# Node rows of a graph network: the second layer norm's scale and shift as a third TensorE product

## The edit

For node rows, `(a2 - mean) * g1 * rstd + be1 + x` is formed in another way. The standard deviation is written as a 97th column of `a2`; TensorE turns these rows, multiplies them by `w1z` (the centring matrix times `g1`, with `be1` as its last row), and VectorE multiplies the product in PSUM by `rstd` and adds `x`, which a second load from memory has put into `x1`. The four `scaled` operations and `add_be1` are gone for node rows. The steps per unit rise from 6 to 7. The edge layers keep the old form.

```diff
-END = NU + 6
+END = NU + 7
+        w1z = sb("w1z", [DA, D])
-                self.z = sb(name + "_z", [P, G, D])
+                self.z = sb(name + "_z", [P, G, D]) if name != "node" else None
+            def load_residual(u):
+                if u.within(NU):
+                    if (u - R).exists:
+                        sp.wait_ge(node.s_o.sem, node.s_o.upto(u - R))
+                    sp.dma_start(node.x1[:, u.slot], node_rows(x, u)).then_inc(node.x1_in[u.slot], 16)
...
# ScalarE, chain
-                if c is node and (t - 5).within(n):
-                    if (t - 7).exists:
-                        act.wait_ge(c.s_o.sem, c.s_o.upto(t - 7))
-                    relu_x1(c, 0, G, t - 5, t)
+                if c is node and (t - 4).within(n):
+                    copy_ut(0, DA, c.s_tp3, c.s_ut3, t - 4, 4)
                 if t.within(n):
                     ...
                     tanh(c.a1[:, t.slot, :, 0:D], k, c.rstd[0][:, w, 0:G], c.s_q1, c.s_a1, t)
+                if c is node and (t - 6).within(n):
+                    ...
+                    relu_x1(c, 0, G, t - 6, t)
                 if (t - 2).within(n):
-                    tanh(c.a2[:, (t - 2).slot], k + 1, ...)
+                    tanh(c.a2[:, (t - 2).slot], 0 if c is node else k + 1, ...)
# TensorE
+            def node_chain(t):
+                c, n, a1, a2 = node, NU, t - 2, t - 4
+                if t.within(n):
+                    ...
+                    turn(c.u[:, t.c % 2], 0, DA, c.s_tp1)
+                if a1.within(n):
+                    ...
+                    turn(c.a1[:, a1.slot, :, 0:DA], 1, DA, c.s_tp2)
+                if t.within(n):
+                    pe.wait_ge(c.s_ut1.sem, c.s_ut1.upto(t))
+                if a2.within(n):
+                    pe.wait_ge(c.s_a2_std.sem, c.s_a2_std.upto(a2))
+                    ...
+                    turn(c.a2[:, a2.slot], 0, DA, c.s_tp3)
+                if t.within(n):
+                    ...
+                    product(0, w0, c.s_q1)
+                if a2.within(n):
+                    pe.wait_ge(c.s_ut3.sem, c.s_ut3.upto(a2))
+                    ...
+                    product(1, w1z, c.s_q3, of=4)
+                if a1.within(n):
+                    pe.wait_ge(c.s_ut2.sem, c.s_ut2.upto(a1))
+                    if t.within(n):
+                        pe.wait_ge(c.s_a1.sem, c.s_a1.upto(t))
+                    ...
+                    product(0, w1n, c.s_q2, of=1)
# VectorE, rstds
                 for g in range(G):
-                    series(s, 1 + g)
-                    if beside:
-                        scaled(node, u, 1, G, w, g)
-                series(s, 5)
-                if (s - 2).within(NU):
-                    add_be1(node, s - 2)
+                    series(s, 2 + g)
+                    if rows:
+                        if g == 0:
+                            dve.wait_ge(node.x1_in[u.slot], node.x1_in.upto(u))
+                            dve.wait_ge(node.s_q3.sem, node.s_q3.upto(u))
+                        i = product_row(node, u, 1, 1, g)
+                        ...
+                    if held and g < G - 1:
+                        hold_link(k, G - 2 - g)
                 series(s, 6)
+            def product_row(c, u, q, b, g):
+                o = G if c is node else 0
+                return dve.scalar_tensor_tensor(out=c.x1[:, u.slot, g, :], in0=qv(q, g),
+                                                scalar=c.rstd[b][:, u.c % 2, o + g:o + g + 1], in1=c.x1[:, u.slot, g, :],
+                                                op0=ALU.mult, op1=ALU.add)
# VectorE, node_apply
+                if (t - 4).within(NU):
+                    dve.tensor_tensor(c.a2[:, (t - 4).slot, :, D], c.var[1][:, w, G:2 * G],
+                                      c.rstd[1][:, w, G:2 * G], ALU.mult).then_inc(c.s_a2_std.sem, 1)
-                u = t - S3 - 1
-                if u.within(EU):
-                    node_rows_and_hold(t, u, w)
-                elif (t - 4).within(NU):
-                    apply_x1(c, t - 4, 1, G, w)
```

More of the change, by code:

```diff
@@ L63 @@
 S3 = S2 + EU + 7
-END = NU + 6
+END = NU + 7
 END3 = EU + 4
-STATS = NU + 5
+STATS = NU + 6
 LNS = 2 * (2 * G + 3 * G)
@@ L274, in __init__ @@
                 self.a1 = ring(name + "_a1", DZ) if name != "e2" else None
-                self.a2 = ring(name + "_a2", D) if name != "e2" else edge.a1[:, :, :, 0:D]
+                self.a2 = ring(name + "_a2", DA if name == "node" else D) if name != "e2" else edge.a1
                 self.x1 = ring(name + "_x1") if name != "e2" else edge.x1
@@ L293, in __init__ @@
                 self.s_h = sem(name + "_h") if name != "e2" else s_rowin.again(1)
-                self.s_z = sem(name + "_z") if name != "e2" else s_cntin.again(1)
+                self.s_z = None if name == "node" else sem(name + "_z") if name != "e2" else s_cntin.again(1)
                 self.s_tp1, self.s_ut1, self.s_q1 = (sem(f"{name}_{k}") for k in ("tp1", "ut1", "q1"))
@@ L300, in __init__ @@
                     self.s_relu = sem(name + "_relu")
-                self.s_xb = sem(name + "_xb") if name != "e2" else s_falls.again(1)
+                self.s_xb = None if name == "node" else sem(name + "_xb") if name != "e2" else s_falls.again(1)
+                if name == "node":
+                    self.x1_in = ring_sems("node_x1_in")
+                    self.s_a2_std, self.s_tp3, self.s_ut3, self.s_q3 = (
+                        sem(f"node_{k}") for k in ("a2_std", "tp3", "ut3", "q3"))
                 if name != "edge":
@@ L337, in build @@
         hd3, sums3 = xd, sums
-        eg3, ab3, ex3, ln3 = node.z, node.h[:, 0], edge.z, node.h[:, 1]
+        eg3, ab3, ex3, ln3 = edge.u[:, 0, :, 0:D], node.h[:, 0], edge.z, node.h[:, 1]
         firsts, masked, masked2 = (msg[:, :, :].rearrange("p g d -> p (g d)")[:, k * P:(k + 1) * P]
@@ L358, in build @@
             "p (k t) -> p k t", k=4) for b in (zs2, zd2))
-        ut = sb("ut", [P, 4, P * G])
+        ut = sb("ut", [P, 5, P * G])
         part, first_row, diff = (ut[:, 1, k * P:(k + 1) * P] for k in range(3))
@@ L414, in build @@
         hs3_laid = zs2_laid.again((0, EU, 16 * G))
-        rows_in = ring_sems("hd3_got")
+        rows_in = sum_stored.again((0, EU, 16))
         back = e2.o_stored.again((0, EU + 1, 16))
@@ L419, in build @@
         in3_loaded = hd_stored.again((0, EU + 1, 16))
-        sum3_stored = sum_stored.again((0, EU, 16))
+        sum3_stored = rows_in.again((0, EU, 16))
         s_ix3, s_ixput3 = s_ix1.again(EU), s_now.again(2 * SEARCH)
@@ L461, in _ @@
                          (g0b[:, :], g0.partition_broadcast(P)), (be0b[:, :], be0.partition_broadcast(P)),
-                         (g1b[:, :], g1.partition_broadcast(P)), (be1b[:, :], be1.partition_broadcast(P))):
+                         (g1b[:, :], g1.partition_broadcast(P)), (be1b[:, :], be1.partition_broadcast(P)),
+                         (w1z[D:DA, :], be1.rearrange("(a d) -> a d", a=1))):
                 sp.dma_start(t, v).then_inc(s_w.sem, 16)
@@ L514, in load_node @@
                     if (u - R).exists:
-                        sp.wait_ge(node.s_xb.sem, node.s_xb.upto(u - R))
+                        sp.wait_ge(node.s_relu.sem, node.s_relu.upto(u - R))
                     sp.dma_start(node.x[:, u.slot], node_rows(x, u)).then_inc(node.loaded[u.slot], 16)
+            def load_residual(u):
[3 more added lines that the diff above has]
+                    sp.dma_start(node.x1[:, u.slot], node_rows(x, u)).then_inc(node.x1_in[u.slot], 16)
             def store_node(u):
@@ L608, in step @@
                 a, b, c = s - S1, s - S2, s - S3
-                store_node(s - 6)
+                load_residual(s - 4)
+                store_node(s - 7)
                 store(sum_tab[0], sums, sum_stored, a - 1, EU, s_sum, G)
@@ L868, in _, with copy_ut @@
         def _(act):
-            def copy_ut(k, n, before, ready, u):
+            def copy_ut(k, n, before, ready, u, to=None):
                 act.wait_ge(before.sem, before.upto(u))
-                nc.scalar.copy(ut[0:n, k, :], TPS[k][0:n, :]).then_inc(ready.sem, 1)
+                nc.scalar.copy(ut[0:n, k if to is None else to, :], TPS[k][0:n, :]).then_inc(ready.sem, 1)
             def tanh(to, k, scale, before, ready, u, n=G):
@@ L876, in tanh @@
                 for g in range(n):
-                    i = nc.scalar.activation(to[:, g, :], qv(k, g), ACT.Tanh, scale=scale[:, g:g + 1])
+                    i = nc.scalar.activation(to[:, g, 0:D], qv(k, g), ACT.Tanh, scale=scale[:, g:g + 1])
                 i.then_inc(ready.sem, 1)
@@ L926, in chain @@
                     tanh(c.a1[:, t.slot, :, 0:D], k, c.rstd[0][:, w, 0:G], c.s_q1, c.s_a1, t)
+                if c is node and (t - 6).within(n):
+                    if (t - 8).exists:
+                        act.wait_ge(c.s_o.sem, c.s_o.upto(t - 8))
+                    relu_x1(c, 0, G, t - 6, t)
                 if (t - 2).within(n):
-                    if (t - 2 - R).exists:
```

(103 more changed lines are left out.)

## The program it belongs to

```python
def _layer(h, src, dst, norm, n_nodes, W, b, g, be):
    h = h @ W
    msg = h[src] * norm[:, None]
    h = jax.ops.segment_sum(msg, dst, num_segments=n_nodes) + b
    h = jnp.tanh(h)
    mu = jnp.mean(h, axis=-1, keepdims=True)
    var = jnp.mean(jnp.square(h - mu), axis=-1, keepdims=True)
    h = (h - mu) * jax.lax.rsqrt(var + LN_EPS)
    return h * g + be
...
h = jnp.maximum(_layernorm(x, axis=-1), 0.0)
x = x + _L0_gnn_ref(h, ...)        # two _layer calls
h = jnp.maximum(_layernorm(x, axis=-1), 0.0)
x = x + _L1_gnn_ref(h, ...)        # node rows without edges: x + h
```

## Where the time went without the edit

| what | value |
|---|---|
| median of three runs | 2698.74 us |
| profiled execution | 2700.19 us, span 2698.4 us |
| VectorE busy | 2405.2 us, 89% |
| ScalarE busy | 1960.5 us, 73% |
| TensorE busy | 1927.9 us, 71% (weight loads 1616.7 us) |
| GpSimd busy | 1234.0 us, 46% |
| mean granted TensorE clock | 0.713 of full speed |
| `node_x` + `be1b` on VectorE (L1532) | about 0.55 us a step |
| `ut` copy on ScalarE (L872) | about 0.59 us each |

### Its profile

The page is one execution under the profiler, slowest core; times in us unless marked ns, Lnnn a source line. Parts: engine busy times, 40 slices in busy tenths (PEclk is TensorE's granted clock), DMA queues, the critical chain, the costliest instruction groups (busy, mean ns, idle before and its releaser), DMA issues.

```text
span 2698.4 us, 49663 instructions
## 1 busy us (share of the span) xinstructions
PE 1927.9 (71%) x9351; PEld 1616.7 (60%) x9351; DVE 2405.2 (89%) x10909; ACT 1960.5 (73%) x6192; POOL 1234.0 (46%) x1489
## 2 busy tenths in 40 slices
PE   3777588877887777676666666666777777589895
PEld 2776456555555555565555555556666666477674
DVE  6999889999999999899999999998999999666664
ACT  2888578888888888766666666667777777477775
POOL 0000176666666664044434434422565562066665
PEclk9878689999999999555555555555555555598987
DMA  5222133343434343233333333332555553266663
GB/s 167 87 89 92 37 97 108 113 122 113 124 111 125 113 120 107 83 112 122 122 119 121 122 121 116 122 98 87 163 153 157 158 154 108 79 166 163 164 159 90
DMA packets 413091, 322.48 MB, mean 120 GB/s; under 512 B 270482, under 2 KB 400301, under 8 KB 412801
## 3 DMA queue, kind: packets, MB, share of 16 engines
q1 hardware_dynamic: 381365, 288.58, 35.0%
q0 software_dynamic: 31584, 32.51, 5.7%
HBM read 182.14 MB, written 161.66 MB: 127 GB/s over the span
## 4 chain that ended last, share of the span: by engine, by line
DVE 33%; ACT 28%; PE 27%; issue 9%; DMA 1%; SPq 1%; DVEq 0%; POOL 0%; ACTq 0%; POOLq 0%
PE q L1028 14%; DVE bn_all L1450 7%; PE tp L1023 7%; ACT node_a L877 5%; ACT node_u L898 4%; ACT node_h L884 3%; ACT ut L872 3%; PE tp L1115 3%; DVE sums L1609 3%; DVE node_x L1559 2%; ACT edge_h L884 2%; ACT edge_a L877 2%; DVE edge_x L1559 2%; DVE e_u L1795 2%; PE q L1162 2%
## 5 line engine op out<-in xcount | busy, mean ns | idle before, releaser
L1028 PE MATMUL q<-w,ut 97*128 97x96 f32 x2354 | 457.5, 356 | 169.5 <-ACT ut L872 130.3
L872 ACT COPY ut<-tp 97x512 f32<-97x512 f32 (+1 forms) x590 | 336.8, 598 | 292.9 <-PE tp L1023 291.6
L1028 PEld LDWEIGHTS q<-w,ut 97*128 97x128 f32 x2354 | 399.8, 257 | 224.2 <-ACT ut L872 177.9
L1023 PE MATMUL tp<-ident,node_u 128*97 128x128 f32 x784 | 188.8, 383 | 421.9 <-ACT node_u L898 299.2
L877 ACT ACTIVATE node_a<-q,rstd_all 128x96 f32<-128x96 f32 x1568 | 395.4, 347 | 94.9 <-PE q L1028 94.2
L1023 PEld LDWEIGHTS tp<-ident,node_u 128*97 128x97 f32 x784 | 140.5, 233 | 480.8 <-ACT node_u L898 341.8
L1028 PE MATMUL q<-w1n,ut 97*128 97x96 f32 x1960 | 373.3, 355 | 1.8 <-ACT ut L872 1.8
L1028 PEld LDWEIGHTS q<-w1n,ut 97*128 97x128 f32 x1960 | 352.4, 269 | 3.1 <-ACT ut L872 3.1
L671 POOL DMA_INDIRECT zs<-z_dst,ixr x196 | 255.2, 1302 | 136.5 <-DMA zs<-z_src 69.3
L884 ACT ACTIVATE node_h<-node_x,node_nb,rstd_all 128x96 f32<-128x96 f32 x784 | 303.6, 468 | 6.8 <-DVE node_nb L1509 6.8
L671 POOL DMA_INDIRECT edge_x<-in_x_dram,ixr x196 | 256.9, 1311 | 89.2 <-issue 68.2
(11 more groups left out here) (287 smaller groups left out, 4554.4 us busy)
## 6 DMA issues: line engine op xcount, KB each, us to landing
node_x<-in_x_dram SPq DMA_DIRECT2D x196, 192.0 KB
out_dram<-node_o SPq DMA_DIRECT2D x196, 192.0 KB, 2.0
sum_tab<-sums SPq DMA_DIRECT2D x98, 192.0 KB, 1.9
hs<-h_src SPq DMA_DIRECT2D x98, 192.0 KB, 3.2
xd<-src_rows SPq DMA_DIRECT2D x25, 512.0 KB, 3.5
z_src<-edge_a SPq DMA_DIRECT2D x49, 196.0 KB, 2.6
z_dst<-ad SPq DMA_DIRECT2D x49, 196.0 KB, 2.7
zs<-z_src SPq DMA_DIRECT2D x49, 196.0 KB, 2.5
```

The source lines that it names most:

```text
L872: nc.scalar.copy(ut[0:n, k, :], TPS[k][0:n, :]).then_inc(ready.sem, 1)
L1023: i = pe.transpose(TPS[k][0:n, g * P:(g + 1) * P], rows[:, g, :], ident[:, :])
L1028: i = pe.matmul(qv(k, g), ut[0:w.shape[0], k, g * P:(g + 1) * P], w[:, :], start=True, stop=True)
```

## Measured

Slower: a run takes 9.5% more time than it did.

The kernel took 2959.51 us (median of four runs, 2956.76 to 2960.4) against 2701.38 us for the kernel before on the same chip: ratio 1.0952, 95% interval 1.0933 to 1.0971. It is slower by 258 us.

The account below looks back on a forecast made before the run. A loop of ScalarE and TensorE was taken to bound the late steps, with the clock deciding its length. Terms +90, +35 and perhaps -25 us sum to +100 us: 2800 us, 8 times in 10 between 2620 and 2940 us.

Parts of the forecast that it names:

- the loop of ScalarE and TensorE: Late steps near 2100 us: ReLU, TensorE's turns to its last product, then tanh close a 7.81 us step before VectorE does.
- The added turn and product lie on the ScalarE and TensorE loop: Late steps: a turn (about 1.1 us) and a product (about 1.9 us) lengthen 7.8 to 10.8 us at half clock.
- The clock decides: Late steps: 10.8 us at half clock, near 7.3 us at full clock; a mixed clock, near 9.2 us, was expected.
- +90 us: Some 65 late steps without a second edge layer, near 9.2 us each at a mixed clock, add 90 us.
- The mixed clock itself: Late steps: TensorE's clock expected between half and full, from 0.51 at 68% busy and 0.85 at 74% busy.
- Saving and longer chains cancel up to step 84: First 84 steps, clock already high: VectorE's saving and the longer chains about cancel, perhaps -25 us.
- +35 us beside the second edge layer: Some 50 steps with the second edge layer: +0.7 us each at a mixed clock, +35 us in all.

## Review

### Why the prediction was wrong

Forecast were 2800 us and a range to 2940; measured were 2959.5 us. The direction was right, and so was the loop of ScalarE and TensorE that was named for it. A second loop, through VectorE, was missed, and most sizes were wrong.

**The main cause of the loss.** ScalarE's list of a step, in its order and with its waits for TensorE, closed the step of the kernel before, and the change put a turn, a copy and a product into that list. With this work alone added to the kernel before, the time was 2918.0 us, 219 us more, and the late step 10.25 us, the changed kernel's 10.24 us. Steps 86 to 201 together took 1331.4 us with it and 1332.6 us in the changed kernel. With VectorE's relief alone, and nothing added to ScalarE and TensorE, the time was 2643.8 us, 55 us less. What VectorE was freed of is thus worth little, although it was the busiest engine at 89% of the span. The Trainium skill, "Perfetto Trace Analysis", section "Identifying the Most-Contended Engine", says to optimize the engine with the highest occupancy first. Here the trace disagrees: in the late steps VectorE was 97% busy, and 1.4 us less of busy time a step brought 0.07 us. The Trainium skill's next section there, "Optimization Strategy", says to find the gaps between slices on the engine so chosen and what blocks them. Done for ScalarE instead, whose gaps all end at TensorE in these steps, that reading gave the answer.

**The new order is slow by itself as well.** With the added turn, copy and product left out of the changed kernel, but `node_h` behind the first tanh and the second product in the first one's PSUM bank, the time was 3006.6 us in one run. With these two put back as well it was 2643.8 us. With `node_h` alone put back, and the added work kept, it was 3042.1 us. In the kernel before, `node_h` moved behind the first tanh and nothing else gave 3001.9 us. So neither part undone alone brings the time back: their prices overlap and can't be added up. Both kernels that have the order without the added work also ran the first edge layer at a lower clock (0.81 and 0.70) than the changed kernel (1.00), so their totals aren't the order's share of the 258 us. In their late steps, at 0.50, the order made 9.82 and 9.37 us of 7.80 us.

**The added turn and product lie on the ScalarE and TensorE loop, 10.8 us a late step at half clock: right, 0.55 us too high.** With the added work alone the step was 10.25 us at clock 0.50. Summing busy times counted what pipelined groups share: by the chain of waits the steps of TensorE in that run are 2.94 us for three turns, then 1.65, 1.71 and 1.72 us for three products, 1.9 us each by their busy time.

**The clock decides, and at a mixed clock the late step is 9.2 us: this step failed.** The clock did become mixed (0.67), and the step was 10.24 us. The prediction took the ScalarE and TensorE loop for the only one and put any wait through VectorE at nothing. A second loop stands beside the first: `node_h`, moved behind the first tanh, releases VectorE's `node_o`, which stands ahead of the reciprocal root that TensorE's first turn needs. VectorE waited 4.0 us a step for `node_h`, TensorE 3.6 us for the root, and I had left this order out. With `node_o` moved behind that root the loop was cut, the clock fell to 0.50, the step was 10.25 us again and the time 2954.4 us. With `node_h` put back instead, most late steps ran at 0.50 and took 10.3 us, but the four that ran at 0.65 took 9.39 to 9.50 us. So for the loop that it knew the 9.2 us were nearly right; the second one held the step some 0.8 us higher. The late stages (steps 132 to 201 and the gap 76 to 86) cost 168 us; forecast were +90 us.

**The mixed clock itself came out by luck.** It was expected because TensorE had run at 0.51 when 68% busy and at 0.85 when 74% busy. That is wrong as a rule: in the late steps TensorE was busy 61% at 0.67 in the changed kernel, and 79% at 0.50 with `node_o` moved.

**Saving and longer chains cancel up to step 84, perhaps -25 us: failed.** Steps 7 to 76 cost 63 us more. VectorE's relief alone brought 22 us there, 17 of them in the search, where VectorE had been the limit. In the first edge layer it brought 0.03 us a step. There ScalarE's busy time rose from 13.28 to 13.92 us a step (478.12 and 501.01 us over 36 steps) and the rest of its step from 1.84 to 2.16 us; together the 0.95 us that the step grew by. VectorE fell from 98% to 86% busy and freed nothing. These are ScalarE's rows there in the changed kernel:

```profile
702.34 1.05 ACT L885 COPY ut<-tp 97x512 f32<-97x512 f32 x2
703.67 0.59 ACT L885 COPY ut<-tp 97x512 f32<-97x512 f32 x1 [0.29 <-PE tp L1038]
704.54 1.04 ACT L890 ACTIVATE node_a<-q,rstd_all 128x96 f32<-128x96 f32 x4 [0.28 <-PE q L1043]
```

The third copy and the two waits are new; before, `node_h` filled the time that the first product takes.

**+35 us beside the second edge layer: too high, 15.6 us over 46 steps.** Relief alone gave -31 us there and the added work alone +17 us. The change, which has both, took what the added work alone took: the relief was out of reach behind the longer list.

**What stays open.** Added work (+219 us) and relief (-55 us) sum to +164 us; the change cost 258 us. Of the other 94 us, 55 are the relief: against the kernel with the added work alone, no stage of the changed kernel is shorter by more than about 1 us. The remaining 39 us are what it cost beyond the added work alone, nearly all before step 86. The shared bank and the new place of `node_h` lie near: in the first edge layer the first tanh's wait for its product (0.28 us a step) is one that the added work alone didn't bring. The changed kernel was not tried with a bank of its own for the second product, so these parts are not told from each other.

### What to carry to other kernels

Before work is moved off the busiest engine, follow one engine's list through a step and ask which waits it has. Here an engine at 73% busy set the late step, and its every gap there ended at the same neighbour. Moving work from VectorE onto a chain that TensorE and ScalarE walk in turn cost most of its length where that chain closed the step (2.45 us a late step), and 0.36 us a step beside the second edge layer. Where an operation covers a wait, its place in the order is part of the design: try the order alone on the old kernel, and expect a second loop when one is cut.

### What the runs showed of the hardware

A change of order on ScalarE alone can cost TensorE its clock, and with it more than idle time. With `node_h` moved behind the first tanh in the kernel before, and nothing else, the first edge layer ran at a granted clock of 0.70 in place of 0.97. TensorE's longest stand in a step grew from 1.34 to 2.17 us, and the products behind it mostly ran at the lower level. The five idle products (ten instructions) then took 7.94 us against 4.48 us; the step grew from 15.12 to 19.75 us. That the longer stand is what cost the clock is not shown apart from the order. The timeline of the kernel with that order, then of the kernel before, in a step near 800 us:

```profile
793.22 2.02 PE L1028 MATMUL q<-w,ut 97*128 97x96 f32 x8 [2.16 <-ACT ut L872]
...
799.59 7.94 PE L1115 MATMUL tp<-ut,ident 97*128 97x512 f32 x10
```

```profile
800.46 1.13 PE L1028 MATMUL q<-w,ut 97*128 97x96 f32 x8 [1.30 <-ACT ut L872]
...
804.68 4.48 PE L1115 MATMUL tp<-ut,ident 97*128 97x512 f32 x10
```

The Trainium skill, "TensorE: Matmul & The Clock Gate", section "What's actually happening", says that the throttled state is the default and activity releases it. These rows fit that for one kernel, but between kernels the busy share did not order the clocks (79% at 0.50 and 61% at 0.67, in the same late steps).

VectorE's multiply and add took 310 ns reading a PSUM product; the same operation took 313 ns in the kernel before, and 311 ns with VectorE's relief alone, reading SBUF. So the move of the operand to PSUM cost nothing that these rows show.
